# A two-layer gated cross-attention block: the prologue in another order, rows of ones placed by transfers, weight layouts and one key copy on ScalarE

## The chip, the cores and the metric

One core of a Trainium2 chip runs the whole program. The metric is the device time of one execution in microseconds (us); the figure for a kernel is the median of its runs. TensorE (PE) multiplies, VectorE (DVE) does elementwise work and reductions, ScalarE (ACT) does exponentials and copies, GpSimd (POOL) fills constants, SyncE (SP) issues most transfers. Each engine works through its own list in order and waits on semaphores.

## The reference

Four batches of 256 tokens with 128 channels pass through two layers. Layer 0 is causal self-attention plus cross-attention on 1601 context tokens (16 heads of 8), and a routed feed-forward net with 8 experts; layer 1 is cross-attention alone and another routed net. Each block is added with a tanh gate:

```python
x = x + jnp.tanh(g_xattn[0]) * _L0_xattn_ref(_layernorm(x), ctx_512, ...)
x = x + jnp.tanh(g_ffn[0])   * _L0_ffn_ref(_layernorm(x), ...)
x = x + jnp.tanh(g_xattn[1]) * _L1_xattn_ref(_layernorm(x), ctx_512, ctx_512, ...)
x = x + jnp.tanh(g_ffn[1])   * _L1_ffn_ref(_layernorm(x), ...)
```

with, in `_L0_xattn_ref`,

```python
y = softmax(where(causal, q @ k.T * scale, -inf)) @ v        # self
y = y + softmax(qc @ kc.T * scale) @ vc                      # cross
```

## The kernel before

**Phases and cycles.** The work is cut into eight phases, one for each batch and layer, batches in pairs. A phase is a row of attention cycles: PE scores 128 keys against all queries (`score_cycle`), ACT takes the exponentials in two pieces (`exps`), PE multiplies them with the values (`value_cycle`, one cycle behind). A phase of layer 0 has 4 self cycles and then 26 cross cycles, a phase of layer 1 has 26 cross cycles. In phase 0 the self cycles are numbered 0 to 3 and the first cross cycle is 4.

**Side steps.** Between the cycles stand side steps of the neighbouring phases: layer norm, projections, key and value layouts, feed-forward nets. Their order is written out by hand in lists of names (`FIRST`, `FIRST_REST`, `SECOND`, ...). `phase_slots` gives every engine the same list; each engine's function `side` does its own part of a step and skips what is not its own. `FIRST` runs before the first self cycle. `FIRST_REST` is spread over the first seven half cycles of phase 0 (`side_slots`). So an engine that waits in one step holds all later steps on that engine.

**The prologue.** Layer norm of batch 0 (`ln_attn`, DVE); `biases` (DVE puts the weights `w_k`, `w_q` and the biases in the kernel's column order); `xT_attn`, `qk_self` (the transposed tokens and their projections); `self_split` (queries and keys in a high and a low part, and the range of the keys); `ctxT` (the context turned); `bound`, `count`, `shift` (below); `cross_weights`; `keys` (cross keys `kf`); `q_cross`; `v_self`; and `key_split`, four DVE steps: the largest and the smallest cross key of each row, then the high part and the low part of the keys, `kp_cross`. `values` are the cross values.

**The shift and its branch.** `bound` and `count` find out whether a cheap bound on the softmax shift is safe for all heads. `shift` reads that flag from memory on DVE and PE and branches: the exact maximum is only computed where the bound is not safe. The data here are safe, so both engines jump over the exact code. DVE then splits the shift, and SP places it into the query operand (`place_shift`, L630).

**Operands and queues.** A key operand has 32 groups of four rows: high, high, low, ones. `ko_self` and the two `ko` tiles are filled with ones by POOL first (L694, L696, in `preset` order), and transfers overwrite three of every four rows: `place_keys` (three transfers of 800 KB for a cross phase, issued by SP) and `place_queries`. SP's list in the prologue is: tokens, weights, context, self queries, layer-1 setup, self shift, second context, feed-forward weights (`load_ffn`, `load_turn`), cross queries, cross keys, cross shift. The first cross cycle waits for cross keys, cross queries and cross shift (L1238 on).

Of the kernel before, what the change touches and what calls it, by code (L numbers as in the profile page):

```python
# [5 lines left out]
F32 = mybir.dt.float32  # L6
# [31 lines left out]
ONES_ROW = 3  # L38
# [124 lines left out]
def shift_steps(a, filler):  # L163
# [4 lines left out]

FIRST = (LN_ATTN + [("biases", 0), ("xT_attn", 0), ("qk_self", 0)] + SELF_SPLIT + CTX + [("bound", SELF), ("count", 0),
         ("cross_weights", 0), ("shift", 0)] + KEYS[0:2] + [("q_cross", 0)] + KEYS[2:] + [("v_self", 0)] + KEY_SPLIT)  # L170
FIRST_REST = VALUES[0:2] + [("bound", CROSS), ("setup", 0)] + VALUES[2:3] + [("count", 1)] + VALUES[3:] + [("shift", 1)]

# [79 lines left out]
def flamingo(nc, x, ctx_512, g_xattn, g_ffn, Wk, bk, Wq, bq, Wv, bv, Wck, bck, Wcq, bcq, Wcv, bcv, Wp, bp,  # L252
             gate_w, w13, w2, W1q, b1q, W1k, b1k, W1v, b1v, W1o, b1o,
             gate1, Wf1, bf1, Wf2, bf2, Ws1, bs1, Ws2, bs2, route_scale, out):
    with ExitStack() as ctx:
# [6 lines left out]
        def sem(name):  # L262
            return ctx.enter_context(nc.semaphore(name))
# [115 lines left out]
        loaded_raw = [sem(f"loaded_raw{i}") for i in range(RAW_SLOTS)]  # L379
        perm_ready = sem("perm_ready")  # L380
        late_ready = sem("late_ready")
        gates_ready = sem("gates_ready")
# [121 lines left out]
        def job_number(F, a):  # L504
# [6 lines left out]
        PRESET = {n: i + 1 for i, n in enumerate(  # L511
            ("late_b_rows", "bounds", "zeros", "self", "cross0", "cross1"))}
        QK_LOADS, CROSS_LOADS, SETUP_LOADS, FFN_LOADS, LATE_LOADS = 8, 6, 9, 8, 8
# [6 lines left out]
        def place_keys(eng, F, a):  # L520

            unread(eng, F, a)
            eng.wait_ge(preset, PRESET["self" if a == SELF else f"cross{F % LANES}"])
# [9 lines left out]
        def _(sp):  # L533
# [24 lines left out]
            for half in range(2):  # L558
                load(qk_raw["ck"][CC * half:CC * half + CC, :], Wck, loaded_cross)
                load(cv_w[0][CC * half:CC * half + CC, :], Wcv, loaded_cross)  # L560
            load(v_w[:], Wv, loaded_cross)

            w13_view = w13.rearrange("e (c i) h -> i (e c) h", i=P)
# [25 lines left out]
            def load_ffn():  # L589
# [9 lines left out]
                load(wp_sb[1][:], W1o, loaded_ffn)  # L599
                sp.wait_ge(perm_ready, 5)  # L600
                for n in range(RAW_SLOTS):
# [14 lines left out]
            def place_queries(F, a):  # L616
                unread(sp, F, a)
                sp.wait_ge(preset, PRESET["self" if a == SELF else f"cross{F % LANES}"])
# [56 lines left out]
        def _(pool):  # L675
# [5 lines left out]
            for t in (ident, ident_bf):  # L681
# [7 lines left out]
                               pattern=[[1, E], [-1, E]], channel_multiplier=0).then_inc(const_ready, 1)  # L689

            pool.memset(late_b_rows, 0.0).then_inc(preset, 1)
            pool.memset(bounds[:], 0.0).then_inc(preset, 1)
# [27 lines left out]
        def _(act):  # L720
# [17 lines left out]
            def side(F, step):  # L738
                kind, i = step
                use = (F,) + step  # L740
                lane = (F + 1) % LANES
                if kind == "setup":
                    act.wait_ge(loaded_setup, 16 * SETUP_LOADS)
# [60 lines left out]
        def _(dve):  # L804
# [70 lines left out]
            def key_split(F, i):  # L875
# [7 lines left out]
                elif i == 2:  # L883
                    wait_positive(dve, k_placed[CROSS], PLACE_K * (F + 1))
                    link(dve.tensor_copy(k_parts[CROSS][:, HIGH, :], kf[:]))
                else:
# [170 lines left out]
            def side(F, name, groups):  # L1057
# [5 lines left out]
                if kind == "biases":  # L1063
                    dve.wait_ge(loaded_qk, 16 * QK_LOADS)
                    dve.tensor_copy(permuting(qk_b_rows), permuted(qk_b_raw)).then_inc(perm_ready, 1)
                    for n in ("k", "q"):
                        dve.tensor_copy(permuting(qk_w[n][:]), permuted(qk_raw[n])).then_inc(perm_ready, 1)
                    dve.wait_ge(const_ready, CONSTS)
# [157 lines left out]
        def _(pe):  # L1226
# [113 lines left out]
            def side(F, name, last):  # L1340
# [10 lines left out]
                elif kind == "biases":  # L1351
                    pe.wait_ge(perm_ready, 3)
                elif kind == "values" and F == PROLOGUE:
# [7 lines left out]
                elif kind == "keys" and layer_of(F + 1) == 0:  # L1361
                    if F == PROLOGUE:
                        pe.wait_ge(perm_ready, 5)
                    spare_read(pe, (F, "ctxT", CB - 2))
# [3 lines left out]
                elif kind == "xT_ffn":  # L1368
                    pe.wait_ge(xn_ffn, F)
                elif kind in ("qk_self", "q_cross"):  # L1370
                    spare_read(pe, (F, "xT_attn", 0))
                elif kind in ("router0", "hidden"):
# [141 lines left out]
```

## Time and profile before

| | us |
|---|---|
| median of 3 runs | 736.51 |
| lowest, highest | 734.78, 737.40 |
| profiled execution, its own time | 734.63 |
| its span in the profile | 732.6 |
| PE busy, share of the span | 600.7, 82% |
| ACT busy, share of the span | 501.6, 68% |
| DVE busy, share of the span | 363.2, 50% |
| first self cycle starts on PE | 39.78 |
| first cross cycle starts on PE | 60.63 |

The profile is one execution. Times in its rows are counted from the start of the span. A timeline row gives the start, the duration of the merged instructions, engine, line, operation, what it writes and reads, and in brackets the idle time of the engine before it with what ended it. A duration contains the time in which an instruction that has begun is held up.

### The profile page before, as it was taken

The page shows a single profiled execution, that of the slowest core. Times are in us where ns is not written, and L with a number is a line of the kernel's source. Part 1 is how long each engine was busy: PE and PEld are TensorE (multiplying, and loading weights), DVE is VectorE, ACT ScalarE, POOL GpSimd, SP SyncE. Part 2 cuts the span into 40 slices and gives each one's busy share as a digit, 9 for nine tenths or more (in the row PEclk, how much of TensorE's full clock was granted, in tenths as well). Part 3 has the DMA queues.
Part 4 walks back from the last instruction along what each step waited for, and adds up shares of the span by engine and source line. Part 5 has one row for each costly group of instructions (what it writes and reads, how often), then busy time and mean ns, then how long its engine had stood idle before and what let it go on. Part 6 is the DMA issues. An engine that isn't in the chain of part 4 may idle for free. (4 is left out here: it accounts for less than half of the span.)

```text
span 732.6 us, 16229 instructions
## 1 busy us (share of the span) xinstructions
PE 600.7 (82%) x6711; PEld 331.9 (45%) x6711; DVE 363.2 (50%) x1076; ACT 501.6 (68%) x605; POOL 20.9 (3%) x31
## 2 busy tenths in 40 slices
PE   0578896889988998699787987899988999778755
PEld 0254452456634564245433444455643556334334
DVE  8571262267523765346626474157541675213355
ACT  0156786775699567888766985775687756898821
POOL 7000000000000000000000000000000000000000
PEclk9997998999999999989989998899999999999975
DMA  2283224000320030120301003000300012100000
GB/s 51 70 259 104 49 81 141 1 2 19 119 62 2 1 137 30 27 80 2 137 20 51 30 1 141 9 1 2 135 33 2 2 57 80 34 2 1 2 7 7
DMA packets 29885, 36.47 MB, mean 50 GB/s; under 512 B 10376, under 2 KB 26342, under 8 KB 29798
## 3 DMA queue, kind: packets, MB, share of 16 engines
q1 hardware_dynamic: 29222, 33.66, 13.9%
q0 software_dynamic: 576, 1.57, 0.6%
q8 instruction: 63, 1.03, 0.6%
q14 instruction: 24, 0.20, 0.1%
HBM read 6.77 MB, written 0.52 MB: 10 GB/s over the span
## 5 line engine op out<-in xcount | busy, mean ns | idle before, releaser
L736 ACT ACTIVATE probs<-score_ps 128x1536 f32<-128x1536 f32 (+1 forms) x448 | 432.1, 1012 | 125.0 <-PE score_ps L1245 112.0
L1276 PE MATMUL acc<-probs,vo 128*9 128x256 f32 (+1 forms) x3328 | 231.0, 394 | 19.8 <-ACT probs L736 11.0
L1245 PE MATMUL score_ps<-qo,ko 32*128 32x256 f32 (+1 forms) x1664 | 108.7, 336 | 41.1 <-ACT probs L736 31.9
L1276 PEld LDWEIGHTS acc<-probs,vo 128*9 128x9 f32 (+1 forms) x3328 | 72.9, 91 | 114.1 <-issue 40.6
L1245 PEld LDWEIGHTS score_ps<-qo,ko 32*128 32x128 f32 (+1 forms) x1664 | 64.2, 187 | 112.8 <-ACT probs L736 76.4
L1443 PE MATMUL spare<-xT,w13T 128*128 128x256 f32 x256 | 71.8, 404 | 5.1 <-DVE y L1045 3.2
L963 DVE STREAM_TRANSPOSE turned<-acc 128x512 f32<-128x512 f32 x24 | 17.2, 717 | 103.4 <-PE acc L1276 98.9
L1443 PEld LDWEIGHTS spare<-xT,w13T 128*128 128x128 f32 x256 | 43.5, 189 | 27.1 <-issue 9.0
L1047 DVE SCALAR_TENSOR_TENSOR y<-spare,combine,y 128x128 f32<-128x128 f32 x112 | 34.0, 346 | 22.0 <-PE spare L1469 14.4
L1448 PE MATMUL spare<-w2T,hidT 128*128 128x128 f32 x256 | 36.4, 285 | 2.0 <-DVE hidT L1177 1.8
L789 ACT ACTIVATE q_sign<-spare 128x512 f32<-128x512 f32 x32 | 19.0, 595 | 26.2 <-PE spare L1443 26.2
L1448 PEld LDWEIGHTS spare<-w2T,hidT 128*128 128x128 f32 x256 | 31.5, 191 | 10.1 <-issue 4.7
L1171 DVE SCALAR_TENSOR_TENSOR hidT<-q_sign,spare 128x512 f32<-128x512 f32 x32 | 22.0, 687 | 26.6 <-ACT q_sign L789 25.4
L1177 DVE SCALAR_TENSOR_TENSOR hidT<-hidT,spare 128x512 f32<-128x512 f32 x32 | 22.0, 688 | 22.7 <-PE spare L1443 22.0
L1413 PE MATMUL spare<-w_cv,cxT 128*128 128x128 f32 (+1 forms) x208 | 32.3, 297 | 0.0
L1413 PEld LDWEIGHTS spare<-w_cv,cxT 128*128 128x128 f32 (+1 forms) x208 | 26.2, 196 | 10.9 <-issue 9.2
L764 ACT ACTIVATE kf<-spare,qk_b 128x512 f32<-128x512 f32 (+1 forms) x32 | 18.8, 604 | 11.4 <-PE spare L1409 11.3
L1469 PE MATMUL spare<-wf,hidT 64*128 64x128 f32 x128 | 21.5, 333 | 2.1 <-issue 1.7
L754 ACT ACTIVATE cxT<-spare 64x512 fp32r<-64x512 f32 (+2 forms) x20 | 8.7, 435 | 21.0 <-PE spare L1404 20.8
L1409 PE MATMUL spare<-cxT,w_ck 128*128 128x512 f32 (+1 forms) x64 | 20.8, 425 | 1.9 <-DVE w_ck L829 1.9
L774 ACT ACTIVATE vo<-spare 128x512 f32<-128x512 f32 (+1 forms) x32 | 16.5, 516 | 8.0 <-PE spare L1413 7.1
L1276 PE MATMUL acc<-probs,vo_self 128*9 128x256 f32 (+1 forms) x256 | 15.4, 363 | 6.4 <-issue 6.4
(181 smaller groups left out, 532.2 us busy)
## 6 DMA issues: line engine op xcount, KB each, us to landing
ko<-kp_cross SPq DMA_DIRECT2D x24, 800.5 KB, 5.5
raw<-in_L_ffn_w_weight SPq DMA_DIRECT2D x12, 256.0 KB, 3.4
qo<-qp_cross SPq DMA_DIRECT2D x24, 128.0 KB, 2.1
cx<-in_ctx SPq DMA_DIRECT2D x4, 384.0 KB
qo_self<-qp_self SPq DMA_DIRECT2D x12, 128.0 KB, 2.3
ko_self<-kp_self POOLq DMA_DIRECT2D x12, 128.0 KB, 2.6
qo<-zeros SPq DMA_DIRECT2D x8, 128.0 KB, 2.1
xs<-in_x SPq DMA_DIRECT2D x4, 128.0 KB, 2.6
```

The costliest lines, as they stand in the source:

```text
L736: act.activation(dst, src, ACT.Exp, scale=SCALE).then_inc(probs_ready, 1)
L789: act.activation(gate_tanh, ps[:], ACT.Tanh, scale=0.5).then_inc(tanh_ready, 1)
L1047: ins = dve.scalar_tensor_tensor(ffn[lane][:, t, :], src, combine[:, t, e:e + 1], ffn[lane][:, t, :], ALU.mult, ALU.add)
L1171: spare_free(dve.scalar_tensor_tensor(hidT[:, i % 2, :, :].rearrange("p c t -> p (c t)"), gate_tanh, 1.0, ps[:], ALU.add, ALU.mult), use)
L1177: spare_free(dve.scalar_tensor_tensor(hid, hid, 0.5, ps[:], ALU.mult, ALU.mult), use)
L1245: mm = pe.matmul(score_ps[0:keys, at:at + nq], k_op[rows, PAIR * g + n, kt * P:kt * P + keys], q_op[rows, PAIR * g + n, q0:T], start=(n == ...
L1276: mm = pe.matmul(acc[32 * i:32 * i + D + 1, T * n + q0:T * n + T], v_op[0:keys, kt, h, :], probs[0:keys, k % PROBS, at:at + nq], start=(kt ...
L1409: mm = pe.matmul(ps[:, 0:c1 - c0], ck_w[layer_of(F + 1)][:, n, :], cxT[lane][:, c0:c1], start=(n == 0), stop=(n == 1))
L1413: mm = pe.matmul(ps[0:rows, n * C:n * C + C], cxT[lane][:, kt * P:kt * P + rows].bitcast(F32), cv_w[layer_of(F + 1)][:], start=True, stop= ...
L1443: mm = pe.matmul(ps[:, n * T:n * T + T], w13T[:, 4 * i + 2 * (kind == "up") + n, :], xT[:], start=True, stop=True, skip_group_check=True)
L1448: mm = pe.matmul(ps[:, t * C:t * C + C], hidT[:, i % 2, n, t * P:t * P + P], w2T[:, 2 * i + n, :], start=(n == 0), stop=(n == 1), skip_gro ...
L1469: mm = pe.matmul(ps[:, n * T + t * C:n * T + t * C + C], gelu[rows, c, t * P:t * P + P], wf2[rows, c, :], start=True, stop=True, skip_grou ...
```

## The change

- POOL no longer fills the two `ko` tiles with ones. It fills only their padding column (`pad0`, `pad1`) and the low half of `kp_cross`, 1601 columns. SP then copies that half into the ones rows of both `ko` tiles with two transfers (`ones_placed`), after the prologue's weight loads. The small `bounds` fill moves to the front.
- ACT, not DVE, puts `w_k`, `w_q`, `w_cq` and the high part of `w_ck` in order (`weights_ready`). DVE keeps the biases and the low part of `w_ck`.
- `count` moves behind the first two key chunks, `shift` behind `v_self`, `q_cross` behind `shift`.
- ACT makes the high part of the first cross keys in one copy (`key_high`), before the first self cycle.
- The key ranges, the low part of the keys and their bound move between the self cycles. `FIRST_REST` has twelve steps in place of eight; the cross `shift` now stands ahead of self cycle 3, and `setup` behind it.

```diff
-FIRST = (LN_ATTN + [("biases", 0), ("xT_attn", 0), ("qk_self", 0)] + SELF_SPLIT + CTX + [("bound", SELF), ("count", 0),
-         ("cross_weights", 0), ("shift", 0)] + KEYS[0:2] + [("q_cross", 0)] + KEYS[2:] + [("v_self", 0)] + KEY_SPLIT)
-FIRST_REST = VALUES[0:2] + [("bound", CROSS), ("setup", 0)] + VALUES[2:3] + [("count", 1)] + VALUES[3:] + [("shift", 1)]
+FIRST = (LN_ATTN + [("biases", 0), ("xT_attn", 0), ("qk_self", 0)] + SELF_SPLIT + CTX + [("bound", SELF),
+         ("cross_weights", 0)] + KEYS[0:2] + [("count", 0)] + KEYS[2:] + [("v_self", 0), ("shift", 0), ("q_cross", 0),
+         ("key_high", 0)])
+FIRST_REST = (KEY_SPLIT[0:1] + VALUES[0:1] + KEY_SPLIT[1:2] + VALUES[1:2] + KEY_SPLIT[2:] + [("bound", CROSS)]
+              + VALUES[2:3] + [("count", 1)] + VALUES[3:] + [("shift", 1), ("setup", 0)])
...
             for t in k_cross:
-                pool.memset(t[:].bitcast(F32), 1.0).then_inc(preset, 1)
+                pool.memset(t[:, :, S:].bitcast(F32), 1.0).then_inc(preset, 1)
+            pool.memset(k_parts[CROSS][:, LOW, :].bitcast(F32), 1.0).then_inc(preset, 1)
...
+            sp.wait_ge(preset, PRESET["ones"])
+            for op in k_cross:
+                sp.dma_start(part_rows(op, ONES_ROW)[:, :, 0:S], k_parts[CROSS][:, LOW, :].bitcast(F32))\
+                  .then_inc(ones_placed, 16)
...
+                if kind == "biases":
+                    act.wait_ge(loaded_qk, 16 * QK_LOADS)
+                    for n in ("k", "q"):
+                        act.activation(permuting(qk_w[n][:]), permuted(qk_raw[n]), ACT.Copy).then_inc(weights_ready, 1)
+                    act.wait_ge(loaded_cross, 16 * CROSS_LOADS)
+                    act.activation(permuting(qk_w["cq"][:]), permuted(qk_raw["cq"]), ACT.Copy).then_inc(weights_ready, 1)
+                    act.activation(permuting(ck_w[0][:, 0, :]), permuted(qk_raw["ck"]), ACT.Copy)\
+                       .then_inc(weights_ready, 1)
+                elif kind == "key_high":
+                    for n in (KB - 2, KB - 1):
+                        spare_read(act, (F, "keys", n))
+                    act.activation(k_parts[CROSS][:, HIGH, :], kf[:], ACT.Copy).then_inc(key_high, 1)
...
                 elif kind == "cross_weights":
-                    dve.wait_ge(loaded_cross, 16 * CROSS_LOADS)
-                    dve.tensor_copy(permuting(qk_w["cq"][:]), permuted(qk_raw["cq"])).then_inc(perm_ready, 1)
-                    weight_parts(ck_w[0], permuted(qk_raw["ck"]), perm_ready)
+                    dve.wait_ge(weights_ready, 4)
+                    dve.tensor_tensor(permuting(ck_w[0][:, 1, :]), permuted(qk_raw["ck"]),
+                                      permuting(ck_w[0][:, 0, :].bitcast(F32)), ALU.subtract).then_inc(perm_ready, 1)
```

What stands in a row on PE from the self `bound` (L1428, then L1458) to the first self score. Here `cxT`, `w_ck` make the cross keys, `ones`, `safe` the count, and COMPARE_AND_BRANCH is the jump of `shift`. Before:

```order
L1428 MATMUL spare<-q_sign,bounds 48x256
L1429 MATMUL spare<-q_sign,bounds 48x256
L1433 MATMUL spare<-ones,safe 1x1
L1284 TENSOR_LOAD flag
L1284 ISA x2
L1287 COMPARE_AND_BRANCH
...
L1409 MATMUL spare<-cxT,w_ck 128x512 x4
L1425 MATMUL spare<-xT,w_cq 128x256
L1409 MATMUL spare<-cxT,w_ck 128x512 x2
L1409 MATMUL spare<-cxT,w_ck 128x66 x2
L1336 MATMUL spare<-w_v,xT 128x128 x2
L1245 MATMUL score_ps<-qo_self,ko_self 128x256 x8
```

and of the change:

```order
L1458 MATMUL spare<-q_sign,bounds 48x256
L1459 MATMUL spare<-q_sign,bounds 48x256
L1439 MATMUL spare<-cxT,w_ck 128x512 x4
L1463 MATMUL spare<-ones,safe 1x1
L1439 MATMUL spare<-cxT,w_ck 128x512 x2
L1439 MATMUL spare<-cxT,w_ck 128x66 x2
L1363 MATMUL spare<-w_v,xT 128x128 x2
L1311 TENSOR_LOAD flag
L1311 ISA x2
L1314 COMPARE_AND_BRANCH
...
L1455 MATMUL spare<-xT,w_cq 128x256
L1272 MATMUL score_ps<-qo_self,ko_self 128x256 x8
```

The jump moved from ahead of all key matmuls to behind them, and the cross query projection moved behind the jump.

PE again, around the second jump, that of the cross shift, between the third and the fourth self cycle (`probs`, `vo_self` is a value cycle, `w_cv` the last cross values). Before:

```order
L1413 MATMUL spare<-w_cv,cxT 65x128
L1245 MATMUL score_ps<-qo_self,ko_self 128x128 x8
L1254 MATMUL score_ps<-later_bf,ident_bf 128x256 x4
L1284 TENSOR_LOAD flag
L1284 ISA x2
L1287 COMPARE_AND_BRANCH
...
L1276 MATMUL acc<-probs,vo_self 9x256 x8
L1397 MATMUL spare<-ident,raw 128x128 x4
L1245 MATMUL score_ps<-qo,ko 128x256 x8
```

and of the change:

```order
L1443 MATMUL spare<-w_cv,cxT 65x128
L1311 TENSOR_LOAD flag
L1311 ISA x2
L1314 COMPARE_AND_BRANCH
...
L1272 MATMUL score_ps<-qo_self,ko_self 128x128 x8
L1281 MATMUL score_ps<-later_bf,ident_bf 128x256 x4
L1303 MATMUL acc<-probs,vo_self 9x256 x8
L1427 MATMUL spare<-ident,raw 128x128 x4
L1272 MATMUL score_ps<-qo,ko 128x256 x8
```

The scores of self cycle 3 moved from ahead of the jump to behind it.

## Rows read from the trace of the kernel before

**Rows 1.** The page's busy times: us, share of the span, instructions

```profile
PE 600.7 (82%) x6711; PEld 331.9 (45%) x6711; DVE 363.2 (50%) x1076; ACT 501.6 (68%) x605; POOL 20.9 (3%) x31
```

**Rows 2.** Timeline, all engines, start to 19 us

```profile
3.35 0.94 POOL L694 MEMSET ko_self<- 128x1024 f32 x1
...
3.89 11.20 DVE L841 TENSOR_SCALAR var<-mv 128x2 f32<-128x2 f32 x1
...
4.25 10.81 POOL L696 MEMSET ko<- 128x6408 f32 x2
...
8.19 0.59 SPq L535 DMA_DIRECT2D w_v<-in_L_xattn_Wv  x1
15.12 0.17 DVE L842 TENSOR_SCALAR rs_half<-var 128x2 uint32<-128x2 uint32 x1
...
17.94 0.27 DVE L1067 COPY w_k<-raw 128x128 f32<-128x128 f32 x1
```

**Rows 3.** Timeline of PE, 18 to 40 us

```profile
18.48 0.24 PE L1394 MATMUL spare<-ident,kf 6*128 6x6 f32 x1 [18.48 <-DVE w_q L1067]
...
33.67 2.05 PE L1409 MATMUL spare<-cxT,w_ck 128*128 128x512 f32 x4 [1.89 <-DVE w_ck L829]
35.80 1.19 PE L1425 MATMUL spare<-xT,w_cq 128*128 128x256 f32 x2
...
39.78 0.80 PE L1245 MATMUL score_ps<-qo_self,ko_self 32*128 32x256 f32 x8
```

**Rows 4.** Timeline of DVE, 31 to 46 us

```profile
31.40 0.14 DVE L915 TENSOR_SCALAR safe<-span 16x1 f32<-16x1 f32 x1
31.82 0.15 DVE L922 TENSOR_SCALAR flag<-spare 1x1 int32<-1x1 f32 x1 [0.28 <-PE spare L1433]
...
33.87 0.28 DVE L860 CAST shift_parts<-qf_self 16x256 fp32r<-16x256 f32 x1 [1.04 <-DVEq L951]
...
37.03 0.48 DVE L891 TENSOR_SCALAR qf_cross<-spare,qk_b 128x256 f32<-128x256 f32 x1 [2.44 <-PE spare L1425]
...
38.93 1.82 DVE L879 TENSOR_REDUCE k_range<-kf 128x1 f32<-128x1601 f32 x1 [0.22 <-ACT kf L764]
...
43.63 1.00 DVE L885 CAST kp_cross<-kf 128x1601 fp32r<-128x1601 f32 x1
44.66 1.83 DVE L887 TENSOR_TENSOR kp_cross<-kf,kp_cross 128x1601 fp32r<-128x1601 f32 x1
```

**Rows 5.** Timeline of SP's queue, 34 to 49 us

```profile
34.67 1.24 SPq L630 DMA_DIRECT2D qo_self<-shift_parts  x2
...
46.57 2.60 SPq L528 DMA_DIRECT2D ko<-kp_cross  x3
```

**Rows 6.** The page's DMA issues: KB each, us from issue to landing

```profile
qo_self<-qp_self SPq DMA_DIRECT2D x12, 128.0 KB, 2.3
```

**Rows 7.** Timeline of PE, 50 to 62 us

```profile
50.75 0.61 PE L1254 MATMUL score_ps<-later_bf,ident_bf 128*128 128x256 bf16 x4
57.76 1.90 PE L1276 MATMUL acc<-probs,vo_self 128*9 128x256 f32 x16 [6.40 <-issue]
59.59 1.11 PE L1397 MATMUL spare<-ident,raw 128*128 128x128 f32 x4
60.63 0.80 PE L1245 MATMUL score_ps<-qo,ko 32*128 32x256 f32 x8
```

**Rows 8.** Timeline of ACT, the first cross exponentials

```profile
61.48 1.94 ACT L736 ACTIVATE probs<-score_ps 128x1536 f32<-128x1536 f32 x2
```

**Rows 9.** Transfers, 54.0 to 55.0 us: busy tenths in slices of 0.025 us, instruction queue

```profile
DMA  9006609900690906606080000070000000022139
...
q8 instruction: 1, 0.02, 6.0%
```

**Rows 10.** Same view, 362.0 to 363.0 us, at a later jump

```profile
DMA  0009000000000000000000000000000000000000
```

**Rows 11.** Timeline of PE behind that later jump

```profile
364.78 0.51 PE L1245 MATMUL score_ps<-qo,ko 32*128 32x256 f32 x8 [2.30 <-issue]
```

More of the change, by code:

```diff
@@ L380, in flamingo @@
         perm_ready = sem("perm_ready")
+        weights_ready = sem("weights_ready")
+        key_high = sem("key_high")
+        ones_placed = sem("ones_placed")
         late_ready = sem("late_ready")
@@ L511, in flamingo @@
         PRESET = {n: i + 1 for i, n in enumerate(
-            ("late_b_rows", "bounds", "zeros", "self", "cross0", "cross1"))}
+            ("bounds", "late_b_rows", "zeros", "self", "pad0", "pad1", "ones"))}
         QK_LOADS, CROSS_LOADS, SETUP_LOADS, FFN_LOADS, LATE_LOADS = 8, 6, 9, 8, 8
@@ L522, in place_keys @@
             unread(eng, F, a)
-            eng.wait_ge(preset, PRESET["self" if a == SELF else f"cross{F % LANES}"])
+            eng.wait_ge(preset, PRESET["self" if a == SELF else "ones"])
+            if a == CROSS and F < LANES:
+                eng.wait_ge(ones_placed, 16 * F + 16)
             eng.wait_ge(k_split[a], job_number(F, a) + 1)
@@ L599, in load_ffn @@
                 load(wp_sb[1][:], W1o, loaded_ffn)
-                sp.wait_ge(perm_ready, 5)
+                sp.wait_ge(weights_ready, 4)
+                sp.wait_ge(perm_ready, 2)
                 for n in range(RAW_SLOTS):
@@ L617, in place_queries @@
                 unread(sp, F, a)
-                sp.wait_ge(preset, PRESET["self" if a == SELF else f"cross{F % LANES}"])
+                sp.wait_ge(preset, PRESET["zeros"])
                 sp.wait_ge(q_split[a], job_number(F, a) + 1)
@@ L689, in _ @@
                                pattern=[[1, E], [-1, E]], channel_multiplier=0).then_inc(const_ready, 1)
+            pool.memset(bounds[:], 0.0).then_inc(preset, 1)
             pool.memset(late_b_rows, 0.0).then_inc(preset, 1)
-            pool.memset(bounds[:], 0.0).then_inc(preset, 1)
             pool.memset(zeros[:], 0.0).then_inc(preset, 1)
@@ L741, in side @@
                 lane = (F + 1) % LANES
-                if kind == "setup":
+                if kind == "biases":
[10 more added lines that the diff above has]
+                    act.activation(k_parts[CROSS][:, HIGH, :], kf[:], ACT.Copy).then_inc(key_high, 1)
+                elif kind == "setup":
                     act.wait_ge(loaded_setup, 16 * SETUP_LOADS)
@@ L883, in key_split @@
                 elif i == 2:
-                    wait_positive(dve, k_placed[CROSS], PLACE_K * (F + 1))
-                    link(dve.tensor_copy(k_parts[CROSS][:, HIGH, :], kf[:]))
+                    if F == PROLOGUE:
+                        dve.wait_ge(key_high, 1)
+                        dve.wait_ge(ones_placed, 16 * LANES)
+                    else:
+                        dve.wait_ge(k_placed[CROSS], PLACE_K * (F + 1))
+                        link(dve.tensor_copy(k_parts[CROSS][:, HIGH, :], kf[:]))
                 else:
@@ L1065, in side @@
                     dve.tensor_copy(permuting(qk_b_rows), permuted(qk_b_raw)).then_inc(perm_ready, 1)
-                    for n in ("k", "q"):
-                        dve.tensor_copy(permuting(qk_w[n][:]), permuted(qk_raw[n])).then_inc(perm_ready, 1)
                     dve.wait_ge(const_ready, CONSTS)
@@ L1351, in side @@
                 elif kind == "biases":
-                    pe.wait_ge(perm_ready, 3)
+                    pe.wait_ge(perm_ready, 1)
                 elif kind == "values" and F == PROLOGUE:
@@ L1362, in side @@
                     if F == PROLOGUE:
-                        pe.wait_ge(perm_ready, 5)
+                        pe.wait_ge(weights_ready, 4)
+                        pe.wait_ge(perm_ready, 2)
                     spare_read(pe, (F, "ctxT", CB - 2))
@@ L1370, in side @@
                 elif kind in ("qk_self", "q_cross"):
+                    if F == PROLOGUE:
+                        pe.wait_ge(weights_ready, 2 if kind == "qk_self" else 3)
                     spare_read(pe, (F, "xT_attn", 0))
```

## Prediction

> **What bounds the kernel now.** I read the busy times first [rows 1]. No engine is busy for the whole span: PE has 82%, ACT 68%, DVE 50%. From the first cross cycle on, PE and ACT drive each other cycle by cycle, in an order that the change leaves alone. Nothing there waits for a fixed point in time, so a first cross cycle that starts a microsecond earlier ends the program a microsecond earlier. All the change can do happens before 61.48 us, where ACT's first cross exponentials start [rows 8]. So I read the first 62 us as one chain of waits.
>
> Its first link is on DVE [rows 2]. The tiny layer-norm step `var`, 128x2, begins at 3.89 and lasts 11.20 us. The next one of its size lasts 0.17. It ends at 15.09; POOL's two fills of `ko` run from 4.25 to 15.06. So DVE is held until POOL runs dry. The second link is PE [rows 3]: it gets its first work at 18.48, has little to do until the key matmuls at 33.67, and works almost without a gap until the first self score at 39.78. The third link is the end of the self cycles [rows 7]: PE stops at 51.36 (50.75 + 0.61), at the jump of the cross shift, for 6.40 us. Its next matmul is at 57.76, and then come a value cycle, a weight turn, and at 60.63 the first cross score. In that stop the instruction queue moves one packet, and only when the key transfers have drained, 54.5 [rows 9]. PE goes on some 3.2 us after that. At a later jump [rows 10, 11] no transfer is in the way: PE stops at 362.48 (364.78 less 2.30), the packet has moved at 362.1, and PE goes on at 364.78, 2.7 us after it.
>
> **The change part by part.** All times of the changed kernel are on the clock of the profiled span.
>
> *The fills.* The two `ko` fills write 2 x 6408 columns in 10.81 us [rows 2]. In their place stand two paddings of four columns and one fill of 1601 columns, 10.81 x 1601 / 12816 = 1.35 us, and some 0.2 for the two small ones. POOL then runs dry at 4.25 + 1.55 = 5.8, and DVE's next step, at 15.12 before, starts at 5.85: 9.25 us earlier. Bounds for this term: if DVE gets in as soon as `ko_self` is filled (3.35 + 0.94 = 4.29), it is 10.8; nothing excludes that DVE is held by something else, and then it is 0 (a rival, below). I take 9.25, since the row shows DVE waiting through two fills that began after it.
>
> The Trainium skill (SBUF — State Buffer, "Who interferes with whom") says that such a DVE step and a POOL instruction exclude each other for one whole instruction of whoever came first. By that, DVE would have gone on at 4.29 before, which [rows 2] contradict, and the sum would be 1.5 us better than mine.
>
> *Weight layouts to ACT.* PE's first matmul at 18.48 waited for DVE's layout of `w_q`, the second of two behind the biases [rows 3]. One such layout lasts 0.27, and two overlap in DVE's pipeline [rows 2], so I take 0.27 less for both together. ACT does them while it has nothing else: its first work in the trace before is the context copy, behind PE's first matmuls. The last of these loads is issued at 8.19 + 0.59 [rows 2], and the xT copy, which follows on DVE, is then due at about 10, so the layouts of the cross weights are not late. So all up to the self bound comes 9.5 us earlier, `safe` at 21.9 in place of 31.40 [rows 4].
>
> *Count, jump and shift behind the keys.* Before, the keys waited for the jump and for three layout copies (31.40 to 33.67, 2.3 us). Now one DVE subtraction on 128x128 stands between, for which I take 0.4: it ends the three layouts before, and the layout copies of that size last 0.27 [rows 2]. Keys at 22.5. PE then does all key matmuls, the count and the self values. Before, keys, cross queries and self values took 6.1 (33.67 to 39.78); less 0.8 to 1.19 for the cross queries, that is about 5.1, and 0.6 for the count and its waits in between: 28.2 [rows 3]. Then the jump. From the flag (31.97) to the next matmul it took 1.7 us, so PE takes up the cross queries between 29 and 30 and needs 1.19 for them. The shift itself runs beside that: flag at 25.0, DVE's jump 1.0, two splits 0.8 (33.87 to 34.67), SP's issue 1.24 and 2.0 to 2.3 us to land, 30.0 [rows 4 to 6]. The first self score can start at 30.5: 9.3 earlier than 39.78. Bounds: 30.0, where the shift lands, to 31.4, if the jump takes 2.3 as one that fetches instructions, and 0.3 around it [rows 11].
>
> *Ones by transfers.* Two more transfers of 800 KB go out at 8.8 on SP, behind all loads of the prologue and ahead of the self queries, which are due at 14.4. Issuing three such takes 2.60 [rows 5], two about 1.75, so SP is free again at 10.6. The three before were issued at 46.57 and drained at 54.5 [rows 5, 9], so two take some 5.5 us and are done at about 16. The self queries land behind them at 18 instead of 17, and the first to need them is the shift placement at 26.8. I cost them at nothing; if that cover fails, the price is at most those 2 us.
>
> *Key ranges between the self cycles.* DVE takes the cross queries at 30.6; from there queries and signs took 1.9 (37.03 to 38.93), the two ranges with the bounds 4.7 (38.93 to 43.63), the low part 1.83 [rows 4]. The high part, 1.00 on DVE, is now one ACT copy while ACT is idle ahead of the first exponentials: nothing on the path. Keys are ready at 30.6 + 1.9 + 4.7 + 1.9 = 39.1 in place of 46.49, and their transfers drain at 46.7, 7.6 later (before 7.9, from 46.57 to 54.5, with more ahead of them in the queue). The new cost: PE's cross bound waits for DVE's ranges, 37.2, and self cycle 2 and the jump queue behind it. PE and DVE reach the jump at about 41.8, where before PE reached it at 51.36.
>
> *The second jump.* Now it stands in the middle of the key transfers (39.1 to 46.7), and self cycle 3 behind it. As in [rows 9], I let the fetch go when these transfers drain: 46.7, and PE goes on 3.2 us later at 49.9. Then come the scores of cycle 3, which before were done. A score took 0.80 and the masks behind it 0.61, so about 1.5 with the start [rows 3, 7]. Then the value cycle 1.90, the turn 0.7 to 1.11 and the score 0.85 until ACT starts [rows 7, 8]: 49.9 + 1.5 + 1.9 + 0.7 + 0.8 = 54.8.
>
> *Sum.* ACT's first cross exponentials at 54.8 in place of 61.48: **6.7 us less**. The parts: 9.5 from the fills and layouts, 1.8 from the keys that no longer wait for the jump, minus 2.0 for jump and cross queries ahead of the first self score (9.3 there); minus 1.9 since the key chain on DVE now starts behind the cross queries (keys 7.4 earlier); plus 0.4 as their transfers find less ahead of them (7.8 at the drained transfers); minus 1.1 for cycle 3 behind the jump. Against the profiled execution, 734.63, that is 727.9. The median of the runs is 1.9 above that execution, so I expect 736.51 - 6.7 = 729.8, rounded to 729.5.
>
> **The rivals.**
>
> *The fetch goes through between the transfers.* PE stops at 41.8, and if the packet moves at once or behind one of the three key transfers (2.5 us), PE goes on between 44.5 and 47.5. Then cycle 3, value cycle and turn take 4.1, and the later of the shift (DVE and SP need some 5 from the jump, and it lands 2 behind the keys, 48.7) and PE itself (44.5 to 47.5 plus 4.1, middle 50) sets the first cross score: exponentials at about 50.9, 10.5 us less, 726.0. For it: [rows 9] can be read as a fetch that waited for the last of the three alone. Against it: 3 us from the stop to the packet is longer than one transfer.
>
> The Trainium skill (DMA: Bandwidth & Descriptors, "Queues, rings and completion order") says that each transfer engine goes round its queues packet by packet. By that the fetch would not wait for the whole queue and this rival would be the outcome; [rows 9], where nothing moved for 3 us, speak for the longer wait.
>
> *The first jump leaves its window too.* More matmuls stand between the start and that jump than before. If it must fetch and is held as long as the second one was, 6.40 in place of 1.7, the cross queries and with them keys and transfers come 4.7 later: 2.0 us less, 734.5. Against it: around 28 us SP has only the small shift to place.
>
> *DVE is not freed: slower.* Should POOL's run of fills not be what holds `var`, all of the chain above stands 9.25 us later and its new costs remain: exponentials at 64.0, **2.6 us more**, 739.1. It decides from the point where DVE's next step starts after 12.5 (5.85 + 6.7). Against it: DVE's step ended 0.03 after POOL's last fill.
>
> **How the numbers follow.** The forecast has 0.65, the fetch between transfers 0.20, the long first jump 0.10, DVE not freed 0.05. This kernel's runs differ by about 0.3%, 2.2 us, and less than that I call the same: 734.3 to 738.7. Faster has the forecast, the first rival and a part of the second, 0.89; same the rest of the second, 0.06; slower 0.05. The forecast's own range is 4.5 (long first jump within its bounds, cycle 3 at its full price) to 8.5 us less (lock freed at 4.29), 728 to 732; with the spread of the runs and the first rival below, 724.8 to 733.5.
>
> **What would show it.** `var` short and DVE's next step near 5.9; PE's first self score near 30.5; the low part of the keys finished near 39; one long stop of PE behind the last cross values, ended by an instruction packet when the key transfers drain near 46.7; exponentials of the first cross cycle near 54.8. The prediction fails if the stop ends well before the transfers drain (faster), if PE's first jump takes over 3 us, or if a later phase grows a stop that the kernel before does not have.

## Result and profile after

| | before | after | predicted |
|---|---|---|---|
| median, us | 735.84 | 728.55 | 729.5 (724.8 to 733.5) |
| lowest, highest, us | 734.78, 737.40 | 728.10, 729.81 | |
| profiled execution, its span, us | 734.63, 732.6 | 728.57, 726.6 | 727.9 for the execution |
| first cross exponentials start, us | 61.48 | 54.08 | 54.8 |

After over before is 0.9907, with a 95% interval of 0.9881 to 0.9933 (four runs each): 7 us faster, and the time forecast lies 1 us from the median. (The 735.84 is of four runs, the three of the table before and one more.)

The page of the changed kernel gives PE nearly the same work, in a shorter span, as [rows 1]:

```profile
PE 602.6 (83%) x6711; PEld 333.8 (46%) x6711; DVE 352.2 (48%) x1071; ACT 504.0 (69%) x610; POOL 11.6 (2%) x32
```

The start, in the timelines of POOL and DVE, answers to [rows 2] and [rows 4]:

```profile
3.34 0.94 POOL L706 MEMSET ko_self<- 128x1024 f32 x1
...
3.81 1.95 DVE L866 TENSOR_SCALAR var<-mv 128x2 f32<-128x2 f32 x1
...
4.24 0.13 POOL L708 MEMSET ko<- 128x4 f32 x2
4.30 1.42 POOL L709 MEMSET kp_cross<- 128x1601 f32 x1
...
5.79 0.17 DVE L867 TENSOR_SCALAR rs_half<-var 128x2 uint32<-128x2 uint32 x1
...
21.81 0.14 DVE L944 TENSOR_SCALAR safe<-span 16x1 f32<-16x1 f32 x1
...
24.82 0.15 DVE L951 TENSOR_SCALAR flag<-spare 1x1 int32<-1x1 f32 x1 [2.45 <-PE spare L1463]
...
30.29 0.48 DVE L920 TENSOR_SCALAR qf_cross<-spare,qk_b 128x256 f32<-128x256 f32 x1 [3.14 <-PE spare L1455]
...
36.95 1.83 DVE L916 TENSOR_TENSOR kp_cross<-kf,kp_cross 128x1601 fp32r<-128x1601 f32 x1 [0.22 <-DVE bounds L896]
```

DVE's tiny `var` still ends when POOL runs dry (5.76 against 5.72), but that is now 9.3 us earlier. The whole DVE chain follows: `safe` at 21.81 in place of 31.40, the low part of the keys finished at 36.95 + 1.83 = 38.78 in place of 46.49.

PE, with [rows 3] and [rows 7] as what stood there before:

```profile
8.89 0.24 PE L1424 MATMUL spare<-ident,kf 6*128 6x6 f32 x1 [8.89 <-DVE kf L1094]
...
22.47 2.05 PE L1439 MATMUL spare<-cxT,w_ck 128*128 128x512 f32 x4 [1.67 <-issue]
...
27.36 1.22 PE L1363 MATMUL spare<-w_v,xT 128*128 128x128 f32 x4 [0.51 <-ACT kf L789]
29.06 1.19 PE L1455 MATMUL spare<-xT,w_cq 128*128 128x256 f32 x2 [0.48 <-ACT vo_self L805]
30.18 0.80 PE L1272 MATMUL score_ps<-qo_self,ko_self 32*128 32x256 f32 x8
...
40.90 0.41 PE L1443 MATMUL spare<-w_cv,cxT 128*65 128x128 f32 x2 [0.38 <-ACT vo L799]
42.85 0.33 PE L1272 MATMUL score_ps<-qo_self,ko_self 32*128 32x128 f32 x2 [1.54 <-issue]
48.92 0.69 PE L1272 MATMUL score_ps<-qo_self,ko_self 32*128 32x128 f32 x6 [5.75 <-issue]
49.54 1.03 PE L1281 MATMUL score_ps<-later_bf,ident_bf 128*128 128x256 bf16 x4
50.50 1.90 PE L1303 MATMUL acc<-probs,vo_self 128*9 128x256 f32 x16
52.33 1.12 PE L1427 MATMUL spare<-ident,raw 128*128 128x128 f32 x4
53.38 0.66 PE L1272 MATMUL score_ps<-qo,ko 32*128 32x256 f32 x8
```

The first jump costs PE nothing: 0.48 us of idle time at 29.06, and that waits for ACT's copy. The second jump itself takes 1.54 us; PE runs two matmuls of self cycle 3 and then stands for 5.75 us, with nothing that the profile shows to wait for. SP's queue and the transfers from 46.0 to 47.0 us, as [rows 5] and [rows 9], show what stands beside that stop; the ones went out at 8.83, as forecast (8.8):

```profile
8.83 1.26 SPq L571 DMA_DIRECT2D ko<-kp_cross  x2
...
39.06 2.71 SPq L535 DMA_DIRECT2D ko<-kp_cross  x3
44.56 1.55 SPq L642 DMA_DIRECT2D qo<-shift_parts  x2
```

```profile
DMA  0990609696099096699009600069107971070761
...
q8 instruction: 1, 0.02, 6.8%
```

The instruction packet (queue q8) starts at 46.37, in the midst of the last key rows, and PE goes on 2.55 us later. The transfers from 48.0 to 49.0 us, in the same slices of 0.025 us, show the last key row at 48.1; it lasts to 48.4:

```profile
DMA  0000730000300002000000000000000000000000
```

ACT reaches the first cross exponentials 7.40 us earlier than [rows 8]:

```profile
54.08 1.94 ACT L749 ACTIVATE probs<-score_ps 128x1536 f32<-128x1536 f32 x2
```

### The profile page after: what moved, and what is told of

It reads as the page before. It is cut to its first block and busy times, and to the rows that moved or that the text cites. A ratio compares the mean times of both kernels' runs of the same rounds, so it can differ in the third digit from the quotient of the medians.

```text
span 726.6 us, 16235 instructions
## 1 busy us (share of the span) xinstructions
PE 602.6 (83%) x6711; PEld 333.8 (46%) x6711; DVE 352.2 (48%) x1071; ACT 504.0 (69%) x610; POOL 11.6 (2%) x32
## 5 line engine op out<-in xcount | busy, mean ns | idle before, releaser
L1272 PE MATMUL score_ps<-qo,ko 32*128 32x256 f32 (+1 forms) x1664 | 109.6, 338 | 41.8 <-ACT probs L749 32.3
L1499 PEld LDWEIGHTS spare<-wf,hidT 64*128 64x128 f32 x128 | 19.1, 239 | 4.1 <-issue 3.3
L1146 DVE TENSOR_TENSOR cxT<-spare,cxT 64x512 fp32r<-64x512 f32 (+2 forms) x20 | 9.8, 489 | 20.2 <-ACT cxT L779 19.5
```

Of the source, the lines that this page charges most:

```text
L1272: mm = pe.matmul(score_ps[0:keys, at:at + nq], k_op[rows, PAIR * g + n, kt * P:kt * P + keys], q_op[rows, PAIR * g + n, q0:T], start=(n == ...
L1499: mm = pe.matmul(ps[:, n * T + t * C:n * T + t * C + C], gelu[rows, c, t * P:t * P + P], wf2[rows, c, :], start=True, stop=True, skip_grou ...
```

## Experiments

Two theories at the start. **Mine**: POOL's fills held DVE and that is nearly all of the gain; what the new order wins at one place it gives back at another; the second jump's stop lasts as long as key transfers are queued. **The rivals**: the gain belongs to the new order and ACT's help; the stop is a length of the jump itself. In the table, "packet" is when the instruction packet starts, "PE on" the next matmul after it, "first cross" ACT's first cross exponentials. The ratio is to the kernel before on the same chip, with its 95% interval; line numbers differ from kernel to kernel.

| run | median, ratio | first self score | keys issued | packet | PE on | first cross |
|---|---|---|---|---|---|---|
| before | 735.84 | 39.78 | 46.57 | 54.98 | 57.76 | 61.48 |
| after | 728.55, 0.9907 | 30.18 | 39.06 | 46.37 | 48.92 | 54.08 |
| e1_fills_back | 736.89, 1.0016 (0.9990 to 1.0043) | 39.49 | 48.49 | 56.34 | 58.63 | 63.23 |
| e2_fills_only | 726.31, 0.9873 (0.9817 to 0.9929) | 29.60 | 37.26 | 45.01 | 47.79 | 51.50 |
| e9_old_order | 725.99, 0.9868 (0.9832 to 0.9905) | 30.20 | 36.55 | 44.82 | 47.61 | 51.33 |
| changed_again | 728.65, 0.9901 (0.9865 to 0.9936) | 30.19 | 39.52 | 46.35 | 48.58 | 53.88 |
| e3_jump_behind_cycle3 | 728.07, 0.9894 (0.9846 to 0.9941) | 30.20 | 39.52 | 46.74 | 49.52 | 53.23 |
| e7_fill_in_gap | 727.25, 0.9876 (0.9838 to 0.9914) | 28.75 | 37.47 | 45.04 | 47.48 | 52.61 |
| e4_longer_queue | 727.08, 0.9887 (0.9841 to 0.9933) | 30.19 | 39.55 | 47.66 | 49.87 | 55.17 |
| e4b_queue_ahead | 726.36, 0.9857 (0.9808 to 0.9907) | 30.17 | 39.84 | 46.65 | 49.07 | 53.67 |
| e11_keys_behind_jump | 728.59, 0.9913 (0.9882 to 0.9944) | 30.18 | 44.22 | 43.06 | 45.75 | 54.42 |
| e6_high_keys_early | 724.80, 0.9861 (0.9825 to 0.9897) | 30.17 | 31.02, 40.56 | 44.51 | 46.83 | 51.89 |
| e10_best | 722.70, 0.9804 (0.9761 to 0.9847) | 28.74 | 29.45, 41.36 | 41.95 | 44.77 | 48.48 |
| e12_best_raw_late | 722.71, 0.9824 (0.9789 to 0.9858) | 28.75 | 29.46, 39.04 | 43.06 | 45.84 | 49.56 |

**The fills taken back: e1.** The changed kernel, with POOL filling both `ko` tiles whole again and without the two transfers of ones.

```diff
-                pool.memset(t[:, :, S:].bitcast(F32), 1.0).then_inc(preset, 1)
-            pool.memset(k_parts[CROSS][:, LOW, :].bitcast(F32), 1.0).then_inc(preset, 1)
+                pool.memset(t[:].bitcast(F32), 1.0).then_inc(preset, 1)
```

> The changed kernel with POOL's two full fills of the ko tiles put back and the two transfers of ones left out; order, ScalarE's layouts and the key copy stay. Theory (the fills hold VectorE, and the whole gain hangs on that): the layer-norm step var lasts about 11.2 us again, everything behind it is 9.3 later than in the changed kernel, first cross exponentials near 63.4 us, time near 737.8, that is 2 us slower than the kernel before. Rival (the new order and ScalarE's help carry a good part of the gain by themselves): first cross exponentials ahead of 60, time 731 to 734.

Its timelines of POOL, DVE and PE:

```profile
3.90 11.19 DVE L858 TENSOR_SCALAR var<-mv 128x2 f32<-128x2 f32 x1
...
4.25 10.81 POOL L701 MEMSET ko<- 128x6408 f32 x2
...
39.49 0.80 PE L1263 MATMUL score_ps<-qo_self,ko_self 32*128 32x256 f32 x8
```

`var` lasts 11.19 us again, and the gain is gone. In this profile what is left of the change (order, ACT's copies) puts the first cross exponentials at 63.23, 1.75 later than in the kernel before.

**The fills alone: e2.** The kernel before, with only this edit, and its waits:

```diff
-                pool.memset(t[:].bitcast(F32), 1.0).then_inc(preset, 1)
+                pool.memset(t[:, :, S:].bitcast(F32), 1.0).then_inc(preset, 1)
+            pool.memset(k_parts[CROSS][:, LOW, :].bitcast(F32), 1.0).then_inc(preset, 1)
...
+                sp.dma_start(part_rows(op, ONES_ROW)[:, :, 0:S], k_parts[CROSS][:, LOW, :].bitcast(F32))\
+                  .then_inc(ones_placed, 16)
```

> The kernel before with the fills alone changed: POOL fills paddings and one 1601-column half, SyncE copies the rows of ones. Order and layouts as before. Theory: all of the chain comes 9.2 earlier as it stands, with the same stop of TensorE of about 6.4 us: first self score 30.6, jump 42.1, first cross exponentials 52.3, time near 726.6, so better than the whole change. Rival (without the new order a part of the 9.2 is lost on a later wait, for a load or for the key transfers): first cross exponentials at 54 or later, time 729 to 733.

The first cross exponentials come at 51.50: 9.98 earlier than before, 2.58 earlier than with the whole change. The medians (726.31 and 728.55) point the same way, but their intervals overlap.

**The old order: e9.** The changed kernel with the lists of the kernel before, `key_high` ahead of `v_self`; ones by transfers and ACT's copies stay.

```diff
+FIRST = (LN_ATTN + [("biases", 0), ("xT_attn", 0), ("qk_self", 0)] + SELF_SPLIT + CTX + [("bound", SELF), ("count", 0),
+         ("cross_weights", 0), ("shift", 0)] + KEYS[0:2] + [("q_cross", 0)] + KEYS[2:] + [("key_high", 0), ("v_self", 0)]
+         + KEY_SPLIT)
+FIRST_REST = VALUES[0:2] + [("bound", CROSS), ("setup", 0)] + VALUES[2:3] + [("count", 1)] + VALUES[3:] + [("shift", 1)]
```

> The changed kernel in the old order of the prologue (cross shift, flag and v_self ahead of the first self score, only the ones by transfers and ScalarE's layouts and high part of the keys kept). Nothing of the computation is left out. Theory A, the fills are the whole gain and the new order costs: first cross exponentials about 50.5 to 51.5, as in the kernel before with only the ones by transfers (51.50), 2.6 to 3.6 earlier than in the changed kernel (54.08); median about 725.5. Theory B, the order carries a part of the gain: first cross exponentials at 54 or later, median 729 or above.

Its timelines of DVE, SP's queue, PE and ACT:

```profile
27.46 0.49 DVE L919 TENSOR_SCALAR qf_cross<-spare,qk_b 128x256 f32<-128x256 f32 x1 [2.89 <-PE spare L1454]
...
36.55 2.71 SPq L534 DMA_DIRECT2D ko<-kp_cross  x3
...
47.61 1.89 PE L1302 MATMUL acc<-probs,vo_self 128*9 128x256 f32 x16 [5.92 <-issue]
...
51.33 1.94 ACT L748 ACTIVATE probs<-score_ps 128x1536 f32<-128x1536 f32 x2
```

ACT's copies show 0.17 here (51.50 to 51.33), less than the 0.20 between the two profiles of the changed kernel (54.08, 53.88), so no gain of theirs is shown. The new order costs 2.75 (51.33 to 54.08), or 2.55 by the second profile. The first self score does not move (30.20, 30.18); in e2 it came at 29.60, where the four matmuls of `v_self` took 0.71 us and not 1.22, but that lead is gone at the keys. DVE takes the cross queries at 30.29 in place of 27.46, so the keys go out 2.51 later and the stop ends 1.31 later (47.61 to 48.92). PE then still has the scores of cycle 3 to do, 1.58 more up to the value cycle at 50.50. In time the two orders are 725.99 and, on the same chip, 728.65, with overlapping intervals.

**Cycle 3 ahead of the jump: e3.** One line, which puts the cross `shift` back behind the scores of self cycle 3:

```diff
-            slots[i * first // len(FIRST_REST)].append((PROLOGUE, step))
+            slots[first - 1 if step == ("shift", 1) else i * first // len(FIRST_REST)].append((PROLOGUE, step))
```

> The changed kernel with the cross shift one place later, so that the scores of self cycle 3 stand ahead of the jump again, as in the kernel before. Theory (the end of the stop is set by the key transfers, so work ahead of the jump is free and work behind it is not): the stop still ends near 48.9, the scores of cycle 3 are done by then, first cross exponentials 1.3 to 1.6 earlier, near 52.6, time near 727.2. Rival (the stop has a fixed length from the jump on): the jump comes 1 us later and the stop ends 1 us later, exponentials within 0.5 of 54.1, time 728.5.

The scores no longer stand behind the stop, the stop ends 0.6 later, and the exponentials come 0.85 earlier (53.23). By the second profile of the changed kernel (48.58, 53.88) it is 0.94 later and 0.65 earlier. So neither expectation fits whole: the stop did move with the jump, and a part of the scores' time is won all the same. The time cannot tell that from nothing.

**A gap ahead of the last fill: e7.** POOL waits for DVE's copy of `xT` before the paddings and the ones.

```diff
+            spare_read(pool, (PROLOGUE, "xT_attn", 0))
```

> The changed kernel with POOL waiting, behind the fill of ko_self, until VectorE has copied xT; only then come the paddings and the 1601 columns of ones, while VectorE waits for TensorE anyway. Theory (VectorE's step var is held as long as POOL's fills follow each other without a gap): var ends at 4.3 in place of 5.76, everything behind it is 1.45 earlier, first self score 28.7, jump 39.9, first cross exponentials 52.7, time near 727.1. Rival (var is held for some other reason until 5.8): no change of var, time 728.5.

```profile
3.35 0.94 POOL L706 MEMSET ko_self<- 128x1024 f32 x1
...
3.82 0.51 DVE L867 TENSOR_SCALAR var<-mv 128x2 f32<-128x2 f32 x1
...
8.93 0.14 POOL L709 MEMSET ko<- 128x4 f32 x2 [4.64 <-DVE xT L1133]
```

In its timelines `var` ends at 4.33, 0.04 behind the `ko_self` fill. So DVE is held for as long as POOL has another fill to go straight on with, and gets in at the first gap. All up to the first self score comes 1.43 earlier.

**No key transfers at the jump: e11.** SP waits for the split cross shift, so that the keys are placed behind the jump.

```diff
                     place_queries(F, CROSS)
+                    if F == 0:
+                        sp.wait_ge(shift_split[CROSS], 1)
                     place_keys(sp, F, CROSS)
```

> The changed kernel with SyncE placing the cross keys only once the split of the cross shift is done (about 44.5 in place of 39.06), so that no key transfer is queued when PE jumps at about 41.3. Nothing of the computation is left out. Theory A, the queued transfers hold the instruction fetch: PE goes on at about 45 to 46 in place of 48.92; the keys then land at about 51 to 52, and the first cross exponentials come at about 52.5 to 54. Theory B, the jump has a length of its own of 7 to 8 us: PE goes on at about 48.9 as before, and the first cross exponentials come at 54 or later.

Its timeline of PE, and the transfers from 43.0 to 44.0:

```profile
42.64 0.33 PE L1274 MATMUL score_ps<-qo_self,ko_self 32*128 32x128 f32 x2 [0.95 <-ACT probs L751]
45.75 0.69 PE L1274 MATMUL score_ps<-qo_self,ko_self 32*128 32x128 f32 x6 [2.79 <-issue]
...
53.58 0.80 PE L1274 MATMUL score_ps<-qo,ko 32*128 32x256 f32 x8 [3.77 <-DMA qo<-shift_parts]
```

```profile
DMA  0090000000000000000000000000009000000000
...
q8 instruction: 1, 0.02, 8.9%
```

The queue is empty, the packet starts at 43.06, 0.09 behind PE's last matmul, and the stop is 2.79 in place of 5.75. So the key transfers account for about 3 us of it. The kernel wins nothing: keys and shift now land later, PE waits for them until 53.58, and the exponentials (54.42) come behind the 52.5 to 54 that I had expected.

**More in the queue: e4 and e4b.** One more transfer of 800 KB, in e4 behind the keys (issued at 42.22), in e4b ahead of the cross queries (at 35.09), with waits for it later on. The edit of e4:

```diff
                     place_keys(sp, F, CROSS)
+                    if F == 0:
+                        sp.dma_start(part_rows(k_cross[1], 0)[:, :, 0:S], k_parts[CROSS][:, HIGH, :].bitcast(F32))\
+                          .then_inc(ones_placed, 16)
```

> The changed kernel with one more transfer of 800 KB on SyncE's queue right behind the three key transfers of phase 0 (it writes rows of the other ko tile that the next phase writes anyway), nothing waits for it near by. Theory (TensorE's instruction fetch moves only when the whole queue of transfers has drained): the instruction packet and the end of the stop come about 2.5 later, TensorE goes on near 51.4 in place of 48.9, time near 731.0. Rival (the fetch takes its turn between transfers, or the stop has its own length): TensorE goes on at 48.9 as before, time within 0.5 of 728.6.

> The changed kernel with one more transfer of 800 KB, this time ahead of the cross queries and keys on SyncE's queue, so some 5 us ahead of TensorE's jump (in e4_longer_queue it stood behind the keys and moved the packet by 1.3 only). Theory, as e4 left it (the fetch waits for what is queued ahead of its request, not for what comes later): transfers that stand ahead of the request now take 2.5 longer, the packet moves near 48.8 and TensorE goes on near 51.4 in place of 48.9, first cross exponentials near 56.5, the time 2.4 above the changed kernel. Rival (the fetch waits a fixed 5 us or so behind the jump): TensorE goes on at 48.9, exponentials 54.1.

The transfers of e4 from its packet on, 47.65 to 49.6:

```profile
DMA packets 132, 0.68 MB, mean 350 GB/s; under 512 B 16, under 2 KB 29, under 8 KB 131
```

In e4 the packet starts at 47.66 while over 0.6 MB are still to come, most of the added transfer, and PE goes on 0.95 later, not 2.5. So "held until all is drained" falls as a rule. But the added transfer did cost something: in the second profile of the changed kernel the keys went out at the same time (39.52 against 39.55) and the packet 1.31 earlier, at 46.35. What made up that 1.31 stays open. e4b told nothing apart: the added transfer used room that was free, and the keys were through as early as before.

**High keys early: e6, e10, e12.** In e6 the two transfers of the high part are issued at 31, as soon as ACT has made it, and the first four feed-forward weight loads go behind the cross shift. e10 is e9 with the early high keys and the gap of e7; e12 is e10 with those loads late.

```diff
+                        sp.wait_ge(ones_placed, 16)
+                        sp.wait_ge(key_high, 1)
+                        for c in range(2):
+                            sp.dma_start(part_rows(k_cross[0], c)[:, :, 0:S], k_parts[CROSS][:, HIGH, :].bitcast(F32))\
+                              .then_inc(k_placed[CROSS], 16)
```

> The changed kernel with the two transfers of the keys' high part moved up on SyncE's queue to right behind ScalarE's copy (near 31 us), and the first four weight loads moved behind the cross shift; only the low part is placed at 39. Theory (the fetch waits for the transfers queued ahead of it): these have drained near 41.5, the packet moves near 42, TensorE goes on near 44.5 in place of 48.9, and the first turn then waits for its weights until 48.3: first cross exponentials near 50, time near 724.4. Rival (a stop of its own length behind the jump): TensorE goes on at 48.9, time 728.5 or more, as the first turn then follows late loads.

> A kernel put together from what was found: ones by transfers, layouts and the high key copy on ScalarE, but the order of the kernel before (jump ahead of the keys, key ranges and bound ahead of the self cycles, cross jump behind the scores of self cycle 3), the high keys placed right behind ScalarE's copy, and POOL's late fill in VectorE's gap. Theory (order of the kernel before costs nothing, transfers drain ahead of the jump): first self score 27.8, low keys finished near 34, jump near 40, packet at once, TensorE goes on near 42.7, first cross exponentials near 46.5 against 54.1 in the changed kernel: time near 721. Rival (the stop stays 6 us long, or the transfers still hold it): exponentials near 49.5, time 724.

> The fastest variant so far (old order, ones in a gap behind the copy of xT, high keys placed early) with the first four weight loads issued behind the cross shift. Nothing of the computation is left out. If the queue ahead of the low keys was what placed them late: low keys placed at about 35 in place of 41.36, PE goes on at about 43 to 44 in place of 44.77, first cross exponentials about 47 in place of 48.48, median about 721.5. If the loads' place does not matter: 48.5 and 722.7 again.

e10 and e12 are the fastest kernels here (722.70 and 722.71); e10 has 0.9804 of the one before, about 13 us. But none of the three reached its forecast for the exponentials: e6 51.89 (50), e10 48.48 (46.5), e12 49.56 (47). In all three the low keys went out later than I had expected. In e12 that was 39.04 and not 35. Its timelines of DVE, SP's queue and PE:

```profile
32.68 1.83 DVE L923 TENSOR_TENSOR kp_cross<-kf,kp_cross 128x1601 fp32r<-128x1601 f32 x1 [0.22 <-DVE bounds L903]
...
30.75 1.32 SPq L543 DMA_DIRECT2D vo<-in_L_ffn_gate_w  x1
32.12 1.27 SPq L543 DMA_DIRECT2D vo<-in_L_ffn_b  x1
33.42 1.14 SPq L543 DMA_DIRECT2D vo<-in_L_ffn_bs  x1
...
39.04 0.54 SPq L536 DMA_DIRECT2D ko<-kp_cross  x1
...
45.84 1.90 PE L1310 MATMUL acc<-probs,vo_self 128*9 128x256 f32 x16 [5.83 <-issue]
```

DVE had the low keys ready at 34.51. SP issues them behind small loads and the cross queries, and right behind the early high keys three of these loads take SP 1.32, 1.27 and 1.14, in e9 0.37, 0.29 and 0.25. In e6 and e10 they take as long. So behind the early high keys SP loses some 2.8 us of what they were to win.

The earlier low keys were no gain: as I read it, the one key transfer now stood ahead of the fetch, and the packet started at 43.06, as its last row, begun at 42.80, ended. In e10, where that transfer was issued at 41.36 and its first long rows moved from 42.56, the packet went at 41.95, between the small ones.

**The changed kernel again.**

> The changed kernel once more, for the scatter of one and the same program: median 728.5 within 1.5, first cross exponentials at 54.1 within 0.5. If the work behind the first cross exponentials differs between programs only by chance, this run too lies off the 672.5 us of the first one by 1 to 3 us; if it belongs to the program, it lies within 0.5 of it.

Its numbers are in the table: 728.65, first cross exponentials at 53.88. From there to the end of the span took 673.2 us, against 672.5 in the first profile. It fits neither of the two expectations neatly.

## Why the prediction was right, and where not

- **What bounds the kernel: right.** Over the 14 rows of the table, time (ratio times 735.84) against first cross exponentials has a slope of 1.02 us per us. What is won ahead of that point is won in the end.
- **Fills and layouts: right.** DVE's next step 5.79 (5.85 forecast), PE's first matmul 9.59 earlier (9.5), `safe` 21.81 (21.9). e1 and e2 show the cause from both sides; the rival of a DVE that is not freed, with its 739.1, is out.
- **Count, jump and shift behind the keys: right in sum, one term off.** Keys 22.47 (22.5), `v_self` ends 28.58 (28.2), first self score 30.18 (30.5). I had bounded the jump between 1.7 and 2.3; PE lost 0.48, to ACT's copy. The rival of a first jump that leaves its window did not occur. e9 shows what this whole move brought: nothing at the first self score (minus 0.2 in my sum).
- **Ones by transfers at nothing: right** as far as the trace goes; the first self score came when it was due.
- **Key ranges: right.** Cross queries 30.29 (30.6), low part of the keys finished 38.78 (39.1), jump reached at 41.31 (41.8). The loss that I took at 1.9 is 2.51 by e9, where the keys go out that much earlier.
- **The second jump: the number nearly, the step not, and the number by luck.** I let the fetch go when the transfers drain, 46.7, and PE go on 3.2 later, 49.9. In the trace the transfers drain at 48.4, 1.7 later than I had it; the packet started 2.0 before that, at 46.37; and PE went on 2.55 behind the packet, at 48.92. My rule with the drain as it was would have put PE at 51.6 and the exponentials at 56.5. The late drain and the early fetch cancel each other. Three things were wrong. The drain: I read the keys of the kernel before as drained at 54.5, but [rows 9] have one more row at 54.67, and the packet in the last slice, at 54.98; from the first issue to the last row it was 8.1 us there and 9.0 in the changed kernel, where I took 7.6 to the end. The term from packet to matmul: 2.78 in the kernel before, 2.2 to 2.8 over all runs. And the rule: the fetch does not wait for an empty queue, as e4 shows it passing a transfer that was issued late.
- **What the fetch does wait for: open in part.** The runs fit best a fetch that waits until the long key transfers issued before it is asked for are wholly or for the most part through: when the packet went, none of their rows had still to start in the kernel before, e9 and e12, and 0.3 MB of 2.5 in changed_again. When PE asks is not in the trace, so this is a reading of the runs, not shown by one of them. A wait for the transfer alone that is under way when PE asks is not excluded, nor is a nearly fixed wait beside key transfers: in nine of the 14 rows the packet went 3.0 to 3.6 us behind PE's last matmul.
- **The rival of a fetch between the transfers** (726.0) was wrong for this kernel. The Trainium skill (DMA: Bandwidth & Descriptors, "Queues, rings and completion order") has each transfer engine go round its queues packet by packet. The trace agrees only in part: in e4 and e10 the packet went ahead of key rows that were still queued, but with key transfers issued before the jump it went 3 us later than without (the changed kernel against e11).
- **Cycle 3 behind the jump: right**, 1.58 measured (1.5).

The 0.7 us between forecast (54.8) and trace (54.08) is the second jump: 0.98 less there, 0.26 more in the steps behind it, as I took 0.7 for the weight turn, which lasts 1.05 up to the first cross score. What matters most stood in my sum, and I drew nothing from it: of the 9.98 that the fills bring, the rest of the change gives 2.6 back (1.8 - 2.0 - 1.9 + 0.4 - 1.1 = -2.8 in the sum), and I presented all parts as one sum instead of asking which of them should stay.

## What to carry to other kernels

Look for a tiny instruction that lasts many times longer than the next one of its kind, and for the engine that falls silent when it ends: breaking up or moving that engine's work was worth more here than the whole new order. Cost each part of a change alone, since a good part can carry a bad one. Where an engine must branch, look at what transfers of long rows were issued ahead of the branch, and issue them earlier (e6, e10), but see what the early transfers do to the queue they stand in. Issuing them behind the branch freed the fetch here and made the keys late (e11).

## What was not expected

- DVE's step is held through POOL's run of fills, not through one. `var` took 11.20 us with 10.81 us of fills queued, 1.95 with 1.5, and 0.51 with a gap. The Trainium skill (SBUF — State Buffer, "Who interferes with whom") has the first comer hold the pair of ports for one whole instruction; the trace agrees with it only where POOL pauses.
- A stop at a jump has two parts here: the packet, which comes 0.1 us (e11) to 4.5 us (e3) after PE's last matmul, and 2.2 to 2.8 us from the packet to the first matmul. The Trainium skill (Runtime: NRT & Kernel Launch, "Instruction fetch mechanics") says that a taken branch whose target lies outside what has been fetched must wait for a fetch. In the changed kernel two matmuls ran behind the jump before the stop; I read that as a target that had been fetched and instructions that ended there, but no row shows what had been fetched.
- The work behind the first cross exponentials is nearly the same in every kernel, yet in one profile each it took 668.6 (e6) to 675.2 us (e9), with no trend against their start. A difference of 2 us between two profiled executions of this program says little; the start of a stage within them says more. A part of this goes with TensorE's clock. The stretch from there to the end in e6 and in e9 (length; busy time and instructions of PE, PEld, DVE, ACT, POOL; mean granted clock; share and GB/s of the transfers):

```profile
51.89:720.50 668.61, 568.60 (x6537) 312.82 (x6529) 323.10 (x983) 486.53 (x581) 4.90 (x9) 0.95 0.13 44
```

```profile
51.33:726.50 675.17, 579.56 (x6537) 316.71 (x6530) 323.23 (x982) 487.38 (x580) 4.92 (x9) 0.93 0.13 44
```

  PE is busy 11 us longer for as many instructions, at 0.93 of the higher level (2.4 GHz) in the mean and not 0.95; the other engines' times are nearly the same. What puts one execution longer at the lower level than another stays open.
